# Feed-forward gating: the product of gate with up moves from VectorE to GpSimd, with a ScalarE copy of up, and the instruction order is set anew

## The diff under test

In both feed-forwards VectorE no longer multiplies by up. ScalarE copies up from PSUM into `h_lean`, an SBUF tile that the rounding used already, in two instructions (512 and 192 columns). GpSimd multiplies `h` by that copy in one instruction of 704 columns. The banks of up are released by ScalarE's copy, and the block maximum waits for GpSimd's product. Because `h_lean` is one buffer, the copy also waits for the rounding of the tile before. The places of nearly all steps have new numbers, so the order on every engine is another one, and in the last batch every listed step has a shift of its own.

```diff
-LAST_AT = {"R1": (66, 3), "R2": (93.7, 3.5)}
+LAST_AT = {"R1": (66, 3), "R2": (94.7, 4)}
+
+
+LAST_SHIFT = {
+    "pe": {
+        ("R1", "turn_x"): -0.531, ("R1", "up0"): 0.028, ("R1", "up1"): 0.71, ("R1", "turn_h"): 0.651,
+        ("R1", "down"): 1.051, ("R1", "a_turn"): 0.552, ("R1", "a_qkv"): 1.073, ("R1", "a_s0"): 0.613,
+        ("R1", "a_s1"): 0.437, ("R1", "a_sum"): 0.459, ("R1", "a_flip"): 0.409, ("R1", "a_turn_y"): 1.638,
+        ("R1", "a_proj"): 0.867, ("R2", "turn_x"): 4.878, ("R2", "up0"): 3.197, ("R2", "up1"): 3.461,
+        ("R2", "turn_h"): 5.863, ("R2", "down"): 8.414,
+    },
+    "dve": {
...
+        ("R1", "copy_u0"): 0.542, ("R1", "copy_u1"): 0.213, ("R2", "copy_u0"): 6.085, ("R2", "copy_u1"): 4.835,
...
+        ("R1", "gate_up"): -0.401, ("R2", "gate_up"): 11.39,
...
-        ("R1", "gate0"): 6.854, ("R1", "up0"): 7.712, ("R1", "gate1"): 8.099, ("R1", "up1"): 8.379,
-        ("R1", "max_h"): 8.561, ("R1", "scale_h"): 8.626, ("R1", "inv_h"): 8.786, ("R1", "lean_h"): 9.543,
...
+        ("R1", "gate0"): 7.637, ("R1", "gate1"): 7.66, ("R1", "max_h"): 8.479, ("R1", "scale_h"): 8.626,
+        ("R1", "inv_h"): 8.687, ("R1", "lean_h"): 9.868, ("R1", "round_h"): 10.046, ("R2", "max_x"): -0.862,
...
+        ("R1", "copy_u0"): 7.622, ("R1", "copy_u1"): 7.642, ("R2", "copy_u0"): 7.12, ("R2", "copy_u1"): 7.666,
...
+        ("R1", "a_proj"): 27.946, ("R1", "below2"): 28.683, ("R1", "gate_up"): 8.588, ("R2", "gate_up"): 8.672,
...
 P_USES = {use: (use, "act", use) for use in ("xT0", "xT1", "u0", "u1", "low", "B")}
 P_USES |= {"dt0": ("dt0", "act", "abs0"), "dt1": ("dt1", "act", "abs1"), "G": ("G", "dve", "inp")}
-FFN_USES = {"xqT": ("turn_x", "act", "turn_x"), "gate0": ("up0", "dve", "gate0"), "up0": ("up0", "dve", "up0"),
-            "both1": ("up1", "dve", "up1"), "hqT0": ("turn_h", "act", "turn_h"),
+FFN_USES = {"xqT": ("turn_x", "act", "turn_x"), "gate0": ("up0", "dve", "gate0"), "up0": ("up0", "act", "copy_u0"),
+            "both1": ("up1", "dve", "gate1"), "hqT0": ("turn_h", "act", "turn_h"),
             "hqT1": ("turn_h", "act", "turn_h"), "down": ("down", "dve", "down")}
 ATTENTION_USES = {"xT": ("a_turn", "act", "a_turn"), "qk": ("a_qkv", "dve", "a_qkv"), "v": ("a_qkv", "act", "a_v"),
                   "S0": ("a_s0", "act", "a_s0"), "S1": ("a_s0", "act", "a_s0"), "S2": ("a_s0", "act", "a_s1"),
@@ -124,6 +166,7 @@
     if b == NB - 1 and part in LAST_AT:
         first, gap = LAST_AT[part]
         at += first - PARTS_AT[part][0] + t * (gap - PARTS_AT[part][1])
+        at += LAST_SHIFT.get(engine, {}).get((part, step), 0.0)
     return round(BEATS * b + at, 6)
 
 
@@ -315,7 +358,7 @@
                 self.x_leaned, self.h_leaned = sem(f"{name}_x_leaned"), sem(f"{name}_h_leaned")
                 self.x_max_ready, self.x_scale_ready = sem(f"{name}_x_max_ready"), sem(f"{name}_x_scale_ready")
                 self.h_max_ready, self.h_scale_ready = sem(f"{name}_h_max_ready"), sem(f"{name}_h_scale_ready")
-                self.gated = sem(f"{name}_gated")
+                self.up_copied, self.multiplied = sem(f"{name}_up_copied"), sem(f"{name}_multiplied")
 
         acc_y, c_rep, inp = bank("acc_y"), bank("c_bank"), bank("inp_bank")
         banks = [bank(f"bank{j}") for j in range(5)]
@@ -571,6 +614,10 @@
                     times(f, b, t, f.x[r][:, :], f.x_inv[r][:, :], f.x[r][:, :], D, f.x_normed, f.x_scaled)
                 elif s == "round_x":
                     times(f, b, t, f.x[r][:, :], f.x_scale[r][:, :], f.x[r][:, :], D, f.x_rounded, f.x_quant)
+                elif s == "gate_up":
+                    for use in ("gate0", "up0", "both1"):
+                        wait_drained(pool, f.part, b, t, use)
+                    pool.tensor_tensor(f.h[r][:, :], f.h[r][:, :], f.h_lean[:, :], ALU.mult).then_inc(f.multiplied, 1)
                 elif s == "up1":
                     times(f, b, t, f.h[r][:, :], f.h_inv[r][:, :], f.h[r][:, :], F, f.h_made, f.h_scaled)
                 elif s == "round_h":
@@ -753,6 +800,19 @@
                         wait_drained(act, f.part, b if t else b - 1, (t - 1) % TILES, use)
                     nc.scalar.activation(f.tanh[half][:, :], src[:, 0:hi - lo], ACT.Tanh, scale=0.5)\
                         .then_inc(f.tanh_ready, 1)
+                elif s == "copy_u0":
+
+                    src, done = wait_filled(act, f.part, b, t, "up0")
+                    if not first(b, t):
+                        act.wait_ge(f.h_rounded, upto(b, TILES, t - 1))
+                    nc.scalar.activation(f.h_lean[:, 0:SPLIT[0][1]], src[:, :], ACT.Copy).then_inc(done, 1)
+                elif s == "copy_u1":
+                    lo, hi = SPLIT[1]
+                    src, _ = wait_filled(act, f.part, b, t, "both1")
+                    if not first(b, t):
+                        act.wait_ge(f.h_rounded, upto(b, TILES, t - 1))
+                    nc.scalar.activation(f.h_lean[:, lo:hi], src[:, hi - lo:2 * (hi - lo)], ACT.Copy)\
+                        .then_inc(f.up_copied, 1)
                 elif s == "turn_h":
                     if not first(b, t):
                         wait_filled(act, f.part, b if t else b - 1, (t - 1) % TILES, "down")
@@ -1304,26 +1364,18 @@
                     j = uses.bank_of(f.part, b, t, "gate0")
                     nc.vector.scalar_tensor_tensor(cols, f.tanh[0][:, :], 1.0, banks[j][:, :],
                                                    ALU.add, ALU.mult).then_inc(drained[j], 1)
-                elif s == "up0":
-                    cols = f.h[r][:, 0:SPLIT[0][1]]
-                    wait_drained(dve, f.part, b, t, "gate0")
-                    src, done = wait_filled(dve, f.part, b, t, "up0")
-                    nc.vector.tensor_tensor(cols, cols, src[:, :], ALU.mult).then_inc(done, 1)
-                elif s in ("gate1", "up1"):
+                elif s == "gate1":
                     lo, hi = SPLIT[1]
                     cols = f.h[r][:, lo:hi]
                     j = uses.bank_of(f.part, b, t, "both1")
-                    if s == "gate1":
-                        dve.wait_ge(f.tanh_ready, upto(b, 2 * TILES, 2 * t + 1))
-                        nc.vector.scalar_tensor_tensor(cols, f.tanh[1][:, :], 1.0, banks[j][:, 0:hi - lo],
-                                                       ALU.add, ALU.mult).then_inc(f.gated, 1)
-                    else:
-                        dve.wait_ge(f.gated, upto(b, TILES, t))
-                        nc.vector.tensor_tensor(cols, cols, banks[j][:, hi - lo:2 * (hi - lo)], ALU.mult)\
-                            .then_inc(drained[j], 1)
+                    dve.wait_ge(f.tanh_ready, upto(b, 2 * TILES, 2 * t + 1))
+                    dve.wait_ge(f.up_copied, upto(b, TILES, t))
+                    if not first(b, t - 1):
+                        wait_drained(dve, f.part, b if t > 1 else b - 1, (t - 2) % TILES, "hqT1")
+                    nc.vector.scalar_tensor_tensor(cols, f.tanh[1][:, :], 1.0, banks[j][:, 0:hi - lo],
+                                                   ALU.add, ALU.mult).then_inc(drained[j], 1)
                 elif s == "max_h":
-                    wait_drained(dve, f.part, b, t, "up0")
-                    wait_drained(dve, f.part, b, t, "both1")
+                    dve.wait_ge(f.multiplied, upto(b, TILES, t))
                     block_max(f.h[r][:, :], F, f.h_max[r][:, :], f.h_max_ready)
                 elif s == "scale_h":
                     block_scale(f.h_max[r][:, :], f.h_scale[r][:, :], 2e-12, f.h_max_ready, f.h_scale_ready, b, t)
```

More of the change, by code:

```diff
@@ L40 @@
 PARTS_AT = {"P": (0, 0, 1), "M": (32, 1, 32), "D": (32, 2, 16), "G": (32, 4, 8), "S": (48.95, 16, 2), "Y": (65.0, 1, 2), "R1": (66, 3, 4), "R2": (95.7, 7, 4)}
-LAST_AT = {"R1": (66, 3), "R2": (93.7, 3.5)}
+LAST_AT = {"R1": (66, 3), "R2": (94.7, 4)}
+LAST_SHIFT = {
[6 rows of a table added]
+    },
+    "dve": {
[10 rows of a table added]
+    },
+    "act": {
[7 rows of a table added]
+    },
+    "pool": {
[5 rows of a table added]
+    },
+    "sp": {
+        ("R2", "down"): 9.347,
+    },
+}
 TIMES = {
     "sp": {
-        ("P", "load"): -0.497, ("P", "keep0"): 20.63, ("P", "keep1"): 27.582, ("D", "spread"): -9.609,
-        ("R2", "down"): 18.594,
+        ("P", "load"): -24.91, ("P", "keep0"): 0.981, ("P", "keep1"): 5.167, ("D", "spread"): -29.206,
+        ("R2", "down"): -1.737,
     },
     "pe": {
[7 rows of a table removed]
[7 rows of a table added]
     },
     "act": {
[13 rows of a table removed]
[14 rows of a table added]
     },
     "dve": {
[14 rows of a table removed]
[13 rows of a table added]
     },
     "pool": {
[5 rows of a table removed]
[5 rows of a table added]
     },
```

## The computation

```python
x = L0_attn_a_x                                   # (16, 512, 256), f32
x = x + state_space_scan(layernorm(x), ...)       # 16 states for each of 256 channels
x = x + ffn(layernorm(x), w_gate, w_up, w_down)
x = x + linear_attention(layernorm(x), ...)       # 16 heads of 16
x = x + ffn(layernorm(x), w_gate, w_up, w_down)

def ffn(x, w_gate, w_up, w_down):                 # widths 256 -> 704 -> 256
    gate = fp4_linear(x, w_gate)
    y = fp4_linear(x, w_up)
    h = silu(gate) * y
    return fp4_linear(h, w_down)

def fp4_linear(x, w):                             # blocks of 16 along the last dim
    return einsum('bsk,nk->bsn', fp4_quant_dequant(x), fp4_quant_dequant(w))

def fp4_quant_dequant(x):
    scale = maximum(max(abs(block)) / 6.0, 1e-12)
    return nearest_of_grid(abs(block / scale)) * sign(block) * scale
```

## The kernel as it stood

| | before |
|---|---|
| runs, us | 2453.37, 2455.58, 2623.25 (median 2455.58) |
| the profiled execution, its own time | 2458.8 us |
| its span in the profile | 2457.1 us |
| mean granted clock of TensorE | 0.935 |
| PE, matmul | 2094.8 us busy, 85% of the span |
| VectorE (DVE) | 2122.1 us, 86% |
| ScalarE (ACT) | 1802.1 us, 73% |
| GpSimd (POOL) | 943.2 us, 38% |

### One profiled run, no edit

The page is one execution under the profiler, slowest core; times in us unless marked ns, Lnnn a source line. Parts: engine busy times, 40 slices in busy tenths (PEclk is TensorE's granted clock), DMA queues, the critical chain, the costliest instruction groups (busy, mean ns, idle before and its releaser), DMA issues.

```text
span 2457.1 us, 40388 instructions
## 1 busy us (share of the span) xinstructions
PE 2094.8 (85%) x12780; PEld 1312.6 (53%) x12844; DVE 2122.1 (86%) x4102; ACT 1802.1 (73%) x3549; POOL 943.2 (38%) x1656
## 2 busy tenths in 40 slices
PE   2438799898989989898989989898998989899986
PEld 1104556464655646465564646465564646556563
DVE  6788798989989898989989898998989899897743
ACT  4477779696878869687887969787786968766441
POOL 3003344344434443443444344343443444344442
PEclk8568899999999999999999999999999999999997
DMA  3342322313232232323123131322223132321000
GB/s 86 81 125 64 86 70 62 85 48 99 54 91 54 66 82 59 88 54 97 54 77 82 47 101 46 102 54 76 69 65 82 51 97 55 82 60 30 5 6 9
DMA packets 104432, 165.95 MB, mean 68 GB/s; under 512 B 15442, under 2 KB 34078, under 8 KB 104222
## 3 DMA queue, kind: packets, MB, share of 16 engines
q1 hardware_dynamic: 104222, 163.37, 24.7%
HBM read 146.55 MB, written 16.78 MB: 66 GB/s over the span
## 4 chain that ended last, share of the span: by engine, by line
PE 52%; ACT 19%; DVE 18%; issue 8%; POOL 4%; DMA 0%; ACTq 0%; POOLq 0%; SPq 0%; DVEq 0%
PE bank L953 12%; PE bank L968 11%; PE bank L950 4%; DVE scan_bufs L1254 4%; PE acc_y L918 4%; PE bank L989 3%; DVE scan_bufs L1264 3%; PE bank L962 2%; PE bank L1006 2%; ACT masked_scores L715 2%; ACT scan_bufs L647 2%; POOL f_h L566 2%; ACT scan_bufs L654 2%; ACT f_hqT L715 2%; PE bank L1034 2%
## 5 line engine op out<-in xcount | busy, mean ns | idle before, releaser
L1254 DVE TENSOR_TENSOR_SCAN scan_bufs<-scan_bufs,inp_bank 128x512 f32<-128x512 f32 x512 | 614.8, 1201 | 18.9 <-ACT scan_bufs L654 18.9
L953 PE MATMUL bank<-w_gu,f_xqT 128*128 128x512 f32 x1024 | 478.4, 609 | 6.7 <-ACT f_xqT L715 3.8
L647 ACT ACTIVATE scan_bufs<-scan_bufs,a_rows 128x512 f32<-128x512 f32 x512 | 367.8, 718 | 15.0 <-DMA scan_bufs<-dt_copy 14.8
L968 PE MATMUL bank<-w_dn,f_hqT 128*128 128x256 f32 x1536 | 363.9, 387 | 3.2 <-ACT f_hqT L715 3.2
L1264 DVE TENSOR_TENSOR scan_bufs<-scan_bufs,c_bank 128x512 f32<-128x512 f32 x512 | 344.1, 672 | 2.7 <-PE c_bank L906 0.6
L968 PEld LDWEIGHTS bank<-w_dn,f_hqT 128*128 128x128 f32 x1536 | 289.3, 193 | 78.9 <-issue 40.7
L654 ACT ACTIVATE scan_bufs<-scan_bufs 128x512 f32<-128x512 f32 x512 | 321.6, 628 | 0.0
L953 PEld LDWEIGHTS bank<-w_gu,f_xqT 128*128 128x128 f32 x1024 | 196.8, 199 | 222.9 <-issue 205.9
L566 POOL TENSOR_TENSOR f_h<-f_h,f_h_inv 128x704 f32<-128x704 f32 x128 | 178.5, 1394 | 307.5 <-DVE f_h_inv L1152 307.4
L566 POOL TENSOR_TENSOR f_h<-f_h,f_h_scale 128x704 f32<-128x704 f32 x128 | 179.4, 1401 | 299.4 <-DVE f_h L1114 299.4
L918 PE MATMUL acc_y<-scan_bufs,sel_y 128*32 128x512 f32 x1024 | 162.3, 711 | 104.2 <-DVE scan_bufs L1264 104.2
(11 more groups left out here) (202 smaller groups left out, 4234.0 us busy)
## 6 DMA issues: line engine op xcount, KB each, us to landing
scan_bufs<-dt_copy SPq DMA_DIRECT2D x512, 256.0 KB, 3.9
xp<-L_attn_a_x SPq DMA_DIRECT2D x16, 512.0 KB, 4.2
dt_copy<-dt SPq DMA_DIRECT2D x32, 256.0 KB, 4.0
out<-x SPq DMA_DIRECT2D x64, 128.0 KB, 3.5
w_attn<-L_attn_b_W_attn SPq DMA_DIRECT2D x1, 768.0 KB
scan_bufs<-L_ffn_w_gate SPq DMA_DIRECT2D x1, 704.0 KB
scan_bufs<-L_ffn_w_up SPq DMA_DIRECT2D x1, 704.0 KB
masked_scores<-L_ffn_w_down SPq DMA_DIRECT2D x1, 704.0 KB
```

Of the source, the lines that this page charges most:

```text
L647: nc.scalar.activation(half, half, ACT.Exp, scale=a_rows[:, c, at:at + 1]).then_inc(root_ready, 1)
L953: last = nc.tensor.matmul(to[:, :], f.xqT[:, k, :], w_gu[:, k, g, lo:hi], start=(k == 0), stop=(k == DH - 1))
L968: last = nc.tensor.matmul(to[:, 0:D], f.hqT[:, k, :], w_dn[:, k, :], start=(k == 0), stop=(k == FK - 1))
L1254: nc.vector.tensor_tensor_scan(half, half, inp[:, :], 0.0, ALU.mult, ALU.add)\
```

## On the chip

Faster: a run takes 1.7% less time than it did.

The changed kernel takes 2411.82 us (median of 4 runs, 2409.38 to 2412.71) where the kernel before took 2454.47 us on the same chip. The ratio is 0.9831, 95% interval 0.9815 to 0.9846: faster by 1.7%, or 42 us. One of the four runs before, at 2623.25 us, was a slow one; the ratio and the 42 us leave it out and compare 2411.82 with 2453.37 us. The profiled execution has a span of 2411.0 us (before 2457.1) and a mean granted clock of 0.95 (before 0.935). The profiled execution of the kernel before took 2458.8 us, some 5 us above that, so the traces differ by 46 us and not by 42.

The account below looks back on a forecast made before the run. PE's idle 9% in the steady part, 180 us, was taken to bound the gain. From 2456 us, minus 45 for VectorE's relief, plus 4 for the longer chain, minus 5 for the last batch's order: 2410 us, 2360 to 2455 in 8 of 10.

Parts of the forecast that it names:

- The bound: Steady stretch: PE and VectorE, both 91% busy, share the limit; afterwards VectorE is near 85% and PE alone at 91%.
- The relief: VectorE: the two products with up go, 86.9 + 45.1 = 132 us, 5.4% of the span, leaving it near 85% busy.
- The steady part: Steady part: PE's idle 9%, 180 us over about 2,000 us, bounds the gain; a quarter returns, about 45 us.
- The two ends: Only the drain was priced: about 4 us added by a longer chain, about 5 us returned by the last batch's order.
- longer chain: Last 107 us: GpSimd's product and hand-overs replace VectorE's 0.68 + 0.35 us, adding about 1 us a tile, 4 us.
- new places: Drain: the new order of the last batch should return a little, about 5 us.
- The costs of the operations: ScalarE: 256 copies, about 117 us, to some 84% busy; GpSimd: 128 products at 1.39 to 1.5 us, to about 49%.
- The scenario of copies that block ScalarE: Copies held by the single buffer keep PSUM banks full, delaying the scan's decays: about 2470 us; over 2% slower had 0.06.

## Looking back

### Why the total was right, and which of its steps were not

**The main cause.** Taking the products off VectorE within the new order made the gain. With the same new order and the products still on VectorE the kernel took 2453.52 us, a ratio of 0.9993 (0.9984 to 1.0002) to the kernel before; with the products on GpSimd as well it took 2411.82 us. In the traces of these two the batch period of the scan falls from 142.5 to 139.15 us, and the steady part by 49.5 us; the fill and the drain get 9.4 us longer, which leaves 40.1 us. The order is a condition as much as a gain: with the operations moved but left at the old places the kernel took 2764.94 us, period 160.3 us, and VectorE was busy only 74% of the span. In the 450 us from 1050 it stood idle 102.5 us, against 40.8 us before; 16.0 us of that its block maximum waited for GpSimd's product, and the larger part went to waits for ScalarE's steps of the same chain.

**The bound.** The prediction said that PE and VectorE, both 91% busy in the steady stretch, shared the limit, and that relief of VectorE would return a part only. That held in kind. When 7.5 us a batch of rounding work were left out on VectorE in the changed kernel, the period fell by 2.0 us; when half of the down projection was left out on TensorE, 10.2 us a batch, it fell by 0.4 us. In that kernel the granted clock fell as well, from 0.950 to 0.928, so PE's busy time fell by 7.2 us a batch only, and what TensorE's relief is worth at an unchanged clock was not measured. The expectation that PE alone would be left as the limit was wrong: VectorE is still the more sensitive of the two in these runs, and neither is full. ScalarE, 85% busy in the steady stretch, was relieved in no run; whether it holds a part of the period stays open.

**The relief.** The prediction took 132 us off VectorE and expected 85% busy. VectorE fell only from 2122.1 to 2058.5 us, 63.6 us, and stood at 89% in the steady stretch. The step took the removed time as gone one for one, and two things stood against it. First, VectorE's instructions overlap their neighbours in the profile, and busy time counts an overlap once: added up one by one, the durations fell by 81 us (2387.8 to 2306.7 us), and with 256 instructions fewer 17 us of overlap went too. Second, the instructions that stayed grew longer by 51 us in all. The new order with the products still on VectorE shows 28 us of it, half of that in the pass that forms `f_x_lean` (mean 411 ns before, 549 ns in the changed kernel):

```profile
L1109 DVE SCALAR_TENSOR_TENSOR f_x_lean<-f_x_abs,f_x 128x256 f32<-128x256 bf16 x128 | 52.6, 411 | 4.5 <-ACT f_x_abs L733 4.5
```

```profile
L1169 DVE SCALAR_TENSOR_TENSOR f_x_lean<-f_x_abs,f_x 128x256 f32<-128x256 bf16 x128 | 70.3, 549 | 16.0 <-ACT f_x_abs L780 15.9
```

The rest comes with the product on GpSimd, most in the scale of h (240 to 326 ns): with that product cut to 64 columns the scale took 205 ns, the lengthening of all instructions was 27 us instead of 51, and VectorE's busy time fell by a further 25.6 us.

**The steady part.** A return of a quarter of PE's idle time, 45 us, was predicted; the steady part became 25.9 us shorter (1964.0 to 1938.1 us). This term was too large by 19 us. It nets two things: the new order by itself lengthened the steady part by 23.6 us, and the move of the products shortened it by 49.5 us. How much of the 23.6 us is due to where the two products were put in that test order, which was made for a kernel without them, stays open.

**The two ends.** The prediction had nothing for the fill and a net gain of 1 us for the drain (4 us of longer chain against 5 us of new places). The fill became 7.3 us and the drain 12.9 us shorter. That term was too small by 19 us, and the two misses cancelled: that the total of 2410 us was met at 2411.82 us is luck, two errors of equal size. The longer chain in the drain is real, 6.2 us when only the products move; the new places alone gave 19.1 us there and 10.5 us in the fill. Without the last batch's own shifts the kernel took 2420.61 us, and its drain 197.0 instead of 186.4 us.

**What the drain gained by.** In good part TensorE's clock. PE's busy time in the drain fell from 164.1 to 153.5 us, though the changed kernel has 24 matmuls more behind its last scan, with the granted clock up from 0.90 to 0.98. The last two down projections took 5.5 us each before, at the lower level of the clock, and 2.83 us each in the changed kernel, at the upper: 5.3 us. On the chain of waits that ends last, PE's part of the last 75 us is 33.4 us before and 27.1 us in the changed kernel. So some 6 of the 12.9 us are seen on that path; the chain could not be followed further back, and the rest stays open. What lets the clock stay up is open too, as PE's busy share at the end is two thirds in both kernels.

**The costs of the operations.** The copies were put at 117 us and took 118.9 us. The product on GpSimd was put at 1.39 to 1.5 us and took 1.69 us; it costs the period at least 1.65 us a batch, which is what cutting it to 64 of 704 columns returned. The scenario of copies that block ScalarE did not come about: in the changed kernel they waited 1.9 + 4.4 us in all for the rounding of the tile before, and VectorE's scans waited 13.7 us in all for ScalarE's decays, against 18.9 us before.

### What to carry to other kernels

When two engines are both near 90% busy in a fixed order, do not take either for a hard limit: price the relief of one at a fraction of the removed work (here 2.0 us of 7.5 us), and count fill, steady part and drain each by itself, as a total can be right by cancelling errors. Work moved to an engine that lies later in the same chain can need a new order on all engines: here it cost 310 us without one and gained 42 us with it. Before moving work to GpSimd, find which VectorE instructions run beside it and get longer; here the passes over two SBUF operands and the small scale did.

### What the runs showed of the hardware

**VectorE's instructions stretch while GpSimd runs.** In the changed kernel two pairs from the timeline (start, duration, engine, line), each first GpSimd and then VectorE:

```profile
1720.59 1.39 POOL L609 TENSOR_TENSOR f_h<-f_h,f_h_inv 128x704 f32<-128x704 f32 x1
```

```profile
1719.97 1.21 DVE L1314 TENSOR_TENSOR_SCAN scan_bufs<-scan_bufs,inp_bank 128x512 f32<-128x512 f32 x1
1721.09 0.16 DVE L1267 BATCH_NORM_AGGREGATE f_mv<-f_st 128x2 f32<-128x6 f32 x1
1721.16 1.09 DVE L1169 SCALAR_TENSOR_TENSOR f_x_lean<-f_x_abs,f_x 128x256 f32<-128x256 bf16 x1
```

```profile
1252.83 2.36 POOL L648 TENSOR_TENSOR p_xn<-dt,u 128x1024 f32<-128x1024 f32 x1
```

```profile
1253.39 0.86 DVE L1201 TENSOR_REDUCE f_h_max<-f_h 128x44 f32<-128x704 f32 x1
1254.28 0.95 DVE L1207 TENSOR_SCALAR f_h_scale<-f_h_max 128x44 f32<-128x44 f32 x1
```

The pass over two SBUF operands takes 0.41 us where GpSimd is idle and 1.09 us here: it ends 0.27 us after the GpSimd instruction. The scale of 44 elements, 0.18 us where GpSimd is idle, takes 0.95 us and ends with GpSimd's. The scan, whose second operand lies in PSUM, and the block maximum beside the same GpSimd instructions keep their 1.21 and 0.86 us. The pairs are no exceptions. Of the 128 passes that form `f_x_lean`, the 51 beside no GpSimd instruction took 0.40 to 0.43 us, and the 77 others up to 1.27 us, 0.64 us in the mean; of the 512 scans none took over 1.22 us, beside GpSimd or not.

Over all of VectorE's instructions, the time above the median of their own form is 21 us before, 40 us with the new order alone, 65 us in the changed kernel and 39 us with the narrow product.

The Trainium skill, page "SBUF — State Buffer", section "Who interferes with whom", says that a VectorE instruction with two SBUF inputs contends with a GpSimd instruction that reads SBUF, through a port pair that the two engines share, and that a block reduction like the maximum here never contends. The trace agrees, by the 0.41 and 1.09 us and the unchanged 0.86 us. The same section lists tensor_scalar, the kind of the scale, among the operations that can take both port pairs, and says that in such a mode the engine that issues first holds the shared pair for its whole instruction and the other is fully blocked. The scale's 0.95 us, which ends with GpSimd's instruction, agrees with that; the pass over two operands does not wait so long: 0.41 us counted from GpSimd's end at 1721.98 us would end at 1722.39 us, and it ended at 1722.25 us.

**The same width on GpSimd has two prices.** The product with a second operand of 704 columns took 1688 ns in the mean (1668 to 1721), those with a second operand of 44 values spread over 704 columns 1388 ns. On VectorE the two products of the kernel before took 679 + 352 = 1031 ns. The Trainium skill, page "GPSIMD Engine Reference", section "Engine selection", puts GpSimd at about twice VectorE's time for two inputs; here the ratio is 1.64, with VectorE's second operand in PSUM and in two instructions.
